# One Trainium2 core, recurrent attention and mixture of experts: a new order of work, 79 expert tiles, and shorter norm and routing steps

**Profile.** One profiled execution on the slowest core, in us unless ns is written; L12 is line 12 of the kernel. 1 busy time (PEld: TensorE's weight loads), 2 busy tenths in 40 slices (PEclk: granted clock), 3 DMA queues, 4 the chain that ended last, 5 costly groups with the idle time before them and its releaser, 6 DMA issues.

```text
span 929.8 us, 24239 instructions
## 1 busy us (share of the span) xinstructions
PE 812.7 (87%) x8068; PEld 592.9 (64%) x8069; DVE 484.6 (52%) x1464; ACT 489.5 (53%) x1153; POOL 554.2 (60%) x695
## 2 busy tenths in 40 slices
PE   3778989898988898989988767999999999999492
PEld 1345555555655555556555446999999999999441
DVE  3446877666766776676666442333333333233066
ACT  2345656555555565555544322566566656556237
POOL 4345577767776787677667661555555554555444
PEclk9988999989898999898888777999999999999797
DMA  4001102111120122111101632222222222222194
GB/s 157 12 26 41 35 26 60 59 44 34 54 65 28 51 53 65 36 42 53 48 25 30 206 96 55 72 69 66 69 69 66 60 68 68 54 64 58 56 351 136
DMA packets 70388, 63.44 MB, mean 68 GB/s; under 512 B 8066, under 2 KB 61704, under 8 KB 70176
## 3 DMA queue, kind: packets, MB, share of 16 engines
q1 hardware_dynamic: 60816, 44.99, 17.0%
q0 software_dynamic: 9216, 17.07, 5.7%
q10 hardware_dynamic: 272, 0.26, 0.1%
HBM read 38.75 MB, written 25.63 MB: 69 GB/s over the span
## 4 chain that ended last, share of the span: by engine, by line
PE 54%; POOL 11%; issue 8%; another core or an unknown queue 5%; DVE 5%; ACT 2%; DMA 2%; DVEq 1%; SPq 0%; POOLq 0%; ACTq 0%
PE psO L615 14%; PE psB L604 14%; PE psO L540 5%; POOL w_ring L937 5%; POOL dispatched_rows L957 3%; PE psB L484 3%; PE psP L331 2%; PE psB L442 2%; PE psO L496 2%; PE psP L412 2%; PE psP L595 2%; PE psB L474 1%; POOL K L926 1%; DVE f_stats L1322 1%
## 5 line engine op out<-in xcount | busy, mean ns | idle before, releaser
L981 POOL DMA_INDIRECT expert_results<-yw_all,rows x160 | 157.8, 986 | 158.4 <-ACT yw_all L854 127.8
L615 PEld LDWEIGHTS psO<-w_sb,hide 128*128 128x128 f32 x1280 | 155.1, 192 | 5.7 <-issue 1.7
L846 ACT ACTIVATE hide<-psB,w_ring 128x256 f32<-128x256 f32 x320 | 125.3, 474 | 61.3 <-PE psB L604 57.0
L615 PE MATMUL psO<-w_sb,hide 128*128 x1280 | 156.2, 275 | 0.6 <-ACT hide L846 0.5
L604 PE MATMUL psB<-x1T,w_ring 128*128 128x256 f32 x640 | 153.9, 384 | 0.4 <-DVE x1T L1274 0.4
L957 POOL DMA_INDIRECT dispatched_rows<-rows,slot x128 | 127.1, 993 | 40.3 <-issue 32.3
L604 PEld LDWEIGHTS psB<-x1T,w_ring 128*128 128x128 f32 x640 | 116.9, 193 | 14.1 <-issue 1.2
L937 POOL TENSOR_TENSOR w_ring<-w_ring,tot 128x128 f32<-128x128 f32 (+2 forms) x160 | 122.3, 786 | 0.0
L1287 DVE TENSOR_TENSOR K<-psO,b_sb 128x256 f32<-128x256 f32 x80 | 33.9, 424 | 169.0 <-PE psO L615 142.0
L924 POOL TENSOR_TENSOR tot<-tot 128x128 f32<-128x128 f32 (+4 forms) x80 | 22.2, 278 | 131.0 <-ACT tot L708 61.2
L854 ACT ACTIVATE yw_all<-K,rows 128x128 f32<-128x128 f32 x160 | 55.5, 394 | 77.7 <-issue 49.5
(11 more groups left out here) (175 smaller groups left out, 1345.6 us busy)
## 6 DMA issues: line engine op xcount, KB each, us to landing
rows<-dispatched_rows SPq DMA_DIRECT2D x80, 132.0 KB
w_sb<-expert_results SPq DMA_DIRECT2D x8, 1024.0 KB, 11.1
h_res<-in_hidden SPq DMA_DIRECT2D x16, 256.0 KB, 3.2
out<-w_sb SPq DMA_DIRECT2D x16, 256.0 KB, 2.3
hT<-in_hidden_t SPq DMA_DIRECT2D x15, 256.0 KB, 4.4
w_sb<-in_w SPq DMA_DIRECT2D x14, 256.0 KB
expert_results<-yw_all,rows POOLq DMA_INDIRECT x160
dispatched_rows<-pad_rows SPq DMA_DIRECT2D x17, 132.0 KB
```

The lines of the kernel that those rows point to most:

```text
L615: last = mm(psO[:, p, s * 128:(s + 1) * 128], hide[p][:, c, s * 128:(s + 1) * 128], w2_sb[:, bass.ds(e, 1), c, :].rearrange("p e c -> p (e ...
L846: last = A(hide[p][:, c, :], psB[:, 2 * p + c // 2, (c % 2) * ST:(c % 2 + 1) * ST], ACT.Relu, bias=w1b[i % W_RING][:, HIDDEN + c:HIDDEN + ...
L981: G.indirect_dma_start(back_dram[:, :], bass.IndirectOffsetOnAxis(row_in[i][:, s, AT_DEST:AT_DEST + 1].bitcast(u32), 0), yw[i][:, s, :], N ...
```

**Old kernel.**

| what | value |
|---|---|
| median of 3 runs | 932.88 us (932.26 to 935.96) |
| the profiled execution's own time | 931.71 us |
| its span | 929.8 us |
| TensorE busy | 812.7 us, 87% of the span |
| VectorE busy | 484.6 us, 52% |
| ScalarE busy | 489.5 us, 53% |
| GpSimd busy | 554.2 us, 60% |

**Task.**

```python
x = hidden                                            # (32, 256, 128)
# attention: token shift, five adaptive mixes, then a recurrence per head
o = jnp.swapaxes(oT, 0, 1)
mean, var = o.mean(-1, keepdims=True), o.var(-1, keepdims=True)
o = ((o - mean) * lax.rsqrt(var + EPS)).reshape(B_, T_, VD)
o = (o * gn_weight + gn_bias) * jax.nn.silu(g)
x = layernorm(x + o @ o_w.T)
# experts: one shared expert and the best 2 of 16 for each of 8192 tokens
logits = x_flat @ router_w + expert_bias
top_vals, top_idx = jax.lax.top_k(logits, TOP_K)
weights = jax.nn.softmax(top_vals, axis=-1)
for e in range(N_EXPERTS):
    y_e = ffn(x_flat, routed_w1[e], routed_b1[e], routed_w2[e], routed_b2[e])
    routed_out += comb[:, e:e + 1] * y_e
out = layernorm(x + shared_out + routed_out)
```

**Change tried.** The group norm's square goes to a buffer of its own, scaled by DV ** -0.5, with a 33rd element per head that holds epsilon, so that one sum gives the variance plus epsilon; the second VectorE operation is gone. The affine result is written to the PSUM bank O0 in place of SBUF, and waits until the placing of the unit before has been read from it. The routing is split in three parts that can stand apart in the order (top, chosen, seen); the conversion of the indices to floats is gone. The destination of each row is kept as an integer within the rows and is raised by a constant every second use of the buffer. The expert tiles are 79 (the bound on the number of tiles that can hold rows), while the table and the row loads stay at 80. The order of steps on TensorE, ScalarE, GpSimd and VectorE is new. Hunks that only declare buffers or set memory, and the expert loops of the engines beside TensorE and GpSimd, are left out.

```diff
@@ -27,7 +27,8 @@
 SUB = ST // 128
 RING = 8
 W_RING = 4
-ETILES = N * TOPK // ST + EXPERTS
+ETILES = (N * TOPK + EXPERTS * (ST - 1)) // ST
+TABLE = -(-ETILES // RING) * RING
 CAP = N + ST
 ROW = C + 4
 AT_W, AT_DEST = C, C + 1
...
@@ -130,8 +131,8 @@

         h_res = sb("h_res", [128, TILES, C])
         norm_work = w1_flat[:, 2 * VD:2 * VD + 4 * UT].rearrange("p (a t) -> p a t", t=UT)
-        o_norm, o_turned, o_aff, o_gated = (norm_work[:, i, :] for i in range(4))
-        o_sq = o_aff
+        o_norm, o_turned, _, o_gated = (norm_work[:, i, :] for i in range(4))
+        o_sq = sb("o_sq", [128, UT // DV, DV + 1])
         o_var, o_rstd = sb("o_var", [128, UT // DV]), sb("o_rstd", [128, UT // DV])
         z = sb("z", [128, TILES, C])
         stats = sb("stats", [128, TILES, 6])
...
@@ -215,7 +216,7 @@


         def pipeline(body):
-            for i in range(-3, UNITS + 4):
+            for i in range(-4, UNITS + 3):
                 def at(d, op, *args):
                     if 0 <= i + d < UNITS:
                         op(i + d, *args)
...
@@ -550,36 +551,36 @@
                     last.then_inc(sem("down_ps"))

             def body(at):
-                at(-1, c_attn)
-                at(1, b_level, 1)
-                at(1, b_level, 0)
-                at(2, a_adapt0)
-                at(-2, f_up, 3)
-                at(2, a_adapt1)
-                at(1, b_level, 2)
-                at(-2, f_down, 0)
-                at(2, a_mix_w_r)
-                at(1, b_level, 3)
-                at(-2, f_down, 1)
-                at(-1, c_turn)
-                at(2, a_decay_hid)
-                at(2, a_r)
-                at(1, b_level, 4)
-                at(-1, c_logits)
-                at(-1, f_up, 0)
-                at(2, a_w)
-                at(1, b_o_near)
-                at(2, a_mix_k_v)
-                at(1, b_k_tok)
-                at(-1, f_up, 1)
-                at(-1, c_place)
-                at(1, b_kv)
-                at(2, a_k)
-                at(2, a_mix_g)
-                at(-1, f_up, 2)
-                at(2, a_v)
-                at(1, b_o_far)
-                at(2, a_g)
+                at(0, f_up, 0)
+                at(2, b_o_near)
+                at(2, b_k_tok)
+                at(3, a_mix_k_v)
+                at(2, b_kv)
+                at(0, f_up, 1)
+                at(0, c_place)
+                at(3, a_k)
+                at(3, a_mix_g)
+                at(3, a_v)
+                at(0, f_up, 2)
+                at(2, b_o_far)
+                at(3, a_g)
+                at(1, c_attn)
+                at(3, b_level, 1)
+                at(3, b_level, 0)
+                at(4, a_adapt0)
+                at(0, f_up, 3)
+                at(4, a_adapt1)
+                at(3, b_level, 2)
+                at(0, f_down, 0)
+                at(4, a_mix_w_r)
+                at(3, b_level, 3)
+                at(0, f_down, 1)
+                at(1, c_turn)
+                at(4, a_decay_hid)
+                at(4, a_r)
+                at(1, c_logits)
+                at(3, b_level, 4)
+                at(4, a_w)

             pipeline(body)

...
@@ -619,12 +620,12 @@
             e_turn(0, 0)
             e_turn(1, 1)
             e_up(0, 0)
-            with pe.Fori(0, ETILES // RING - 1) as ring:
+            with pe.Fori(0, (ETILES - 1) // RING) as ring:
                 for i in range(RING):
                     e_turn(pe.snap(ring * RING + (i + 2)), (i + 2) % RING)
                     e_up(pe.snap(ring * RING + (i + 1)), (i + 1) % RING)
                     e_down(pe.snap(ring * RING + i), i)
-            for j in range(ETILES - RING, ETILES):
+            for j in range((ETILES - 1) // RING * RING, ETILES):
                 if j + 2 < ETILES:
                     e_turn(j + 2, (j + 2) % RING)
                 if j + 1 < ETILES:
...
@@ -761,13 +762,15 @@

             def c_sq(u):
                 done(act, "o_sb", u)
-                before(act, "o_gated", u)
-                act.nop(nofuse=True)
-                A(o_sq, o_sb[u % 2][:, :], ACT.Square).then_inc(sem("o_sq"))
+                before(act, "o_var", u)
+                act.nop(nofuse=True)
+                A(o_sq[:, :, 0:DV], o_sb[u % 2][:, :].rearrange("p (n v) -> p n v", v=DV), ACT.Square, scale=DV ** -0.5).then_inc(sem("o_sq"))

             def c_aff(u):
                 done(act, "o_turned", u)
-                A(o_aff[:, :], o_turned, ACT.Identity, bias=col("gn_b"), scale=col("gn_w")).then_inc(sem("o_aff"))
+                before(act, "place", u)
+                act.nop(nofuse=True)
+                A(O0, o_turned, ACT.Identity, bias=col("gn_b"), scale=col("gn_w")).then_inc(sem("o_aff"))

             def scattered(u, back):
                 if u >= back:
...
@@ -809,32 +812,32 @@
                 A(hid[:, c, :], O1, ACT.Relu, bias=col(f"shared_b1_{c}")).then_inc(sem(f"hid{c}"))

             def body(at):
-                at(1, a_decay)
-                at(-1, c_aff)
                 at(0, b_o)
-                at(-2, f_hid, 2)
                 at(1, a_g)
                 at(1, a_v)
                 at(2, a_adapt0)
                 at(-2, f_hid, 3)
+                at(2, a_adapt1a)
                 at(2, a_adapt1b)
-                at(2, a_adapt1a)
                 at(-1, c_x1)
                 at(0, c_sq)
                 at(-1, c_x1T)
                 at(2, a_decay_hid)
+                at(-1, c_logits)
                 at(2, a_r)
-                at(-1, c_logits)
                 at(2, a_w)
-                at(1, b_chunk_decay)
-                at(-1, c_rows1)
                 at(-1, f_hid, 0)
                 at(1, b_k_tok)
+                at(1, b_chunk_decay)
+                at(2, a_r_near)
                 at(-1, f_hid, 1)
-                at(2, a_r_near)
                 at(2, a_k)
+                at(-1, c_rows1)
                 at(2, a_k_near)
+                at(2, a_decay)
                 at(-1, c_top_exp)
+                at(0, c_aff)
+                at(-1, f_hid, 2)

             pipeline(body)

...
@@ -958,28 +960,33 @@
                                          rows[k][u % 2][:, j, :], None).then_inc(sem(f"scattered{u % 2}"), 16)

             def body(at):
-                at(-1, b_step, 4)
-                at(-2, c_o_rstd)
-                at(-4, c_scatter, 1)
-                at(-4, c_scatter, 2)
-                at(0, b_step, 0)
-                at(-4, c_scatter, 3)
-                at(0, b_step, 1)
-                at(-2, c_rstd)
-                at(0, b_step, 2)
-                at(-3, c_scatter, 0)
-                at(0, b_step, 3)
+                at(3, b_step, 3)
+                at(3, b_step, 4)
+                at(2, c_o_rstd)
+                at(0, c_scatter, 1)
+                at(0, c_scatter, 2)
+                at(4, b_step, 0)
+                at(0, c_scatter, 3)
+                at(4, b_step, 1)
+                at(2, c_rstd)
+                at(4, b_step, 2)
+                at(1, c_scatter, 0)

             pipeline(body)

+
+            def e_scatter(j, i):
+                pool.wait_ge(sem("e_yw"), j + 1)
+                pool.nop(nofuse=True)
+                for s in range(SUB):
+                    G.indirect_dma_start(back_dram[:, :], bass.IndirectOffsetOnAxis(row_in[i][:, s, AT_DEST:AT_DEST + 1].bitcast(u32), 0),
+                                         yw[i][:, s, :], None, bounds_check=TRASH - 1, oob_is_err=False).then_inc(sem(f"e_back{i // 2}"), 16)

             with pool.Fori(0, ETILES // RING) as ring:
                 for i in range(RING):
-                    pool.wait_ge(sem("e_yw"), ring * RING + (i + 1))
-                    pool.nop(nofuse=True)
-                    for s in range(SUB):
-                        G.indirect_dma_start(back_dram[:, :], bass.IndirectOffsetOnAxis(row_in[i][:, s, AT_DEST:AT_DEST + 1].bitcast(u32), 0),
-                                             yw[i][:, s, :], None, bounds_check=TRASH - 1, oob_is_err=False).then_inc(sem(f"e_back{i // 2}"), 16)
+                    e_scatter(pool.snap(ring * RING + i), i)
+            for j in range(ETILES // RING * RING, ETILES):
+                e_scatter(j, j % RING)


             def f_scales(u):
...
@@ -1009,7 +1016,9 @@
             dve.wait_ge(sem("v_mean"), 2)
             V.tensor_tensor(v_wc[:, :, :], v_wt, v_mean[:, :].unsqueeze(2).broadcast_to([C, NH, DV]), ALU.subtract).then_inc(sem("v_wc"))
             dve.wait_ge(sem("zeroed"), 1)
-            dve.wait_ge(sem("dest0"), 1)
+            dests = [r[:, :, :, AT_DEST].bitcast(i32) for r in rows_both]
+            for p in range(2):
+                V.tensor_scalar(dests[p], mat("token_no").rearrange("p (n k) -> p k n", k=TOPK), float(p * TOPK * UT), None, ALU.add)

             def a_delta(u):
                 dve.wait_ge(sem(f"h_in{u % 2}"), (u // 2 + 1) * 16)
...
@@ -1074,9 +1083,7 @@
                 done(dve, "o_sq", u)
                 before(dve, "o_rstd", u)
                 dve.nop(nofuse=True)
```

(160 more changed lines are left out.)

1 line of the change is left out of this document (removed).

**Predicted.** TensorE was taken as closest to setting the pace, busy 173 of 190 us in the attention stage. From 932.9 us, 3.8 (tile) and 6.4 (VectorE's operations and new order, 16 units) gave 922.7, say 923 us; range 908 to 935.

**Outcome.** Run time went down by 4.9%.

The changed kernel takes 887.28 us (median of 10 runs, 883.1 to 896.2) against 933.55 us for the kernel before in the same comparison (931.68 to 938.67). The ratio is 0.9513, 95% interval 0.9477 to 0.9548: 4.9% faster, about 46 us. The prediction said 923 us.

The account below looks back on a forecast made before the run.

Parts of the forecast that it names:

- The tile, 3.8 us, on the path: Expert stage: one expert tile fewer saves 3.8 us, all on the path, since TensorE is the bound there.
- VectorE's shorter operations, 0.1 us in a unit: Attention stage: removed variance operation, destination casts and smaller copies mostly fill VectorE's idle time; 0.1 us of a unit counted.
- The new order, 0.3 us in a unit, by shortening the wait of VectorE's state: Attention stage: TensorE's earlier K transposition and k-v product shorten VectorE's 2.4 us wait for the state's input; 0.3 us a unit.
- TensorE's work in a unit is the same, which caps this.: Attention stage: TensorE's unchanged work in a unit limits what the new order's 0.3 us term can gain.
- ScalarE's copy of the second rows ahead of GpSimd's first step, up to 0.62 us a unit lost: Attention stage, strongest opposing case: this copy between K and K_near costs 0.62 us in 16 units, 9.9 us; kernel 939 us.

**Why the prediction was wrong.**

The main cause of the 46 us is where TensorE's k-v product stands against GpSimd's indirect scatters. GpSimd issues four scatters in a row in each unit. With the old order the product fell into their middle, the semaphore that tells of it was raised 3.79 us after its last matmul, and everything behind it on TensorE, K's projection above all, was announced 1.2 to 3.3 us late too. With the new order the product is nearly over when the first scatter starts and is announced 1.08 us late, K 1.21 us. Two comparisons show it: the changed kernel with the product alone moved back behind the second shared group and the placing took 932.5 us where the kernel before, measured beside it, took 919.5 us (the whole change is 4.9% below the kernel before, this one 1.6% above); and with the rows stored by SyncE's plain DMAs in place of the scatters (at fixed places, so without the right output), the old and the new kernel took the same, 859.5 and 859.4 us, where the kernel before took 919.5 and 919.6 us beside them. TensorE was then busy for 187 to 188 of 190 us of the attention stage, against 173 in the kernel before.

Point by point:

- **The tile, 3.8 us, on the path.** Right: from the first up-matmul to the last down-matmul the expert stage is 3.7 us shorter (302.85 to 299.11 us).
- **VectorE's shorter operations, 0.1 us in a unit.** Undersized, and a term is missing. With all changed operations, 79 tiles and the old order a unit at full clock fell from 30.30 to 29.72 us, 0.58 us; the whole kernel gained 0.6%, tile included. The prediction gave no price to the affine result's move to PSUM. With it the first large multiplication of GpSimd, which runs beside VectorE's multiplication of that result, takes 1.50 us in place of 1.94, 0.44 us in each unit. How much of the 0.58 us this is was not shown by a run of its own; nor was what the shorter operations themselves are worth.
- **The new order, 0.3 us in a unit, by shortening the wait of VectorE's state.** This step failed. The place was right; the size was not, because the cause of the wait was taken wrongly: from 29.72 to 27.91 us, the order is worth 1.8 us of a unit at full clock. The prediction took the 2.42 us in which VectorE waited for the k-v product as time that TensorE needed to come to it. The product had been over since 256.84, and the state's step started at 260.73; the releaser was printed as "remote", which is to say that no instruction's end explains it. And ScalarE's copy of K, whose input was over at 257.42 and which feeds GpSimd's whole chain, started at 260.77: a wait of 3.4 us in each unit that was not looked at, though it was the longest total in the list of waits (37.1 us in 11 units).
- **"TensorE's work in a unit is the same, which caps this."** Wrong. The work is the same, but it does not cap the gain: TensorE was busy for only 173 of 190 us. Its projection of V waited for that copy of K and started after 1.72 us of idle time, so held signals came back to TensorE as idle time.
- **The clock was left out of the sum.** TensorE was idle less, and its clock fell less: 54.6 us at 1.2 GHz between about 130 and 460 us before, 13.7 us after. In the kernel before a unit with 6.8 us of the lower clock took 31.6 to 32.1 us against 30.3 us without. Mean units went from 31.48 to 28.36 us, 3.1 us, of which 2.4 us show at full clock and the other 0.7 us are the clock's. The kernel with the product moved back shows the same the other way: 29.88 us at full clock, 32.42 us in the mean. How long a unit is does not settle it alone: the old order with the changed operations had 61.4 us of the lower clock at 29.72 us a unit, the kernel before with four steps moved (K's transposition and the product earlier on TensorE, two copies on ScalarE) 20.5 us at 29.85 us. What of the stalls brings the clock down stays open.
- **ScalarE's copy of the second rows ahead of GpSimd's first step, up to 0.62 us a unit lost.** It did not land: GpSimd was then still issuing its last scatter, until 274.94 us, and started its first step at 275.26.

The sum that holds, by the two traces: the fourth k-v product starts 2.5 us earlier (126.3 in place of 128.8 us); from there to the last one, 12 units, it is 339.5 us in place of 378.7, 39.2 us less; the tile is 3.7 us; and 2.3 us come back between the last product and the expert stage and after it. Together 43.1 us, as in the two spans (929.8 and 886.7 us).

The Trainium skill bears on two of these readings. "TensorE: Matmul & The Clock Gate", section "The cost: per-tile semaphore tail", says that raising a semaphore at a matmul's end costs some 26 ns for each and that these raises come one after another. Where no scatter runs, the trace agrees: signals come 0.01 to 0.11 us after their group. The held ones are 0.75 to 3.85 us late, which that section does not account for; four that were held together in the kernel before came out 0.04 to 0.06 us apart (260.61, 260.67, 260.71 and 260.75). "DMA: Bandwidth & Descriptors", section "SWDGE vs HWDGE vs iDMA", says that DMAs issued from GpSimd have their descriptors written by GpSimd's cores into rings in SBUF, and that those of SyncE and ScalarE don't touch this path. It speaks of VectorE and GpSimd there, not of TensorE, but the plain stores, which held no signal, fit it.

What stays open is why TensorE's signals are held, and which. In the kernel before, the second shared group and the placing, which end 0.4 and 0.9 us after the first scatter's start and ahead of the product, were announced 0.01 us late. And a scatter beside a matmul is not enough: in the expert stage of the kernel before, where GpSimd issues two scatters for each tile, the last down-matmul of a tile ends 0.28 us after the start of a scatter, and until about 790 us its signal is 0.01 us late in 57 of 58 tiles; only after that do many come 1 to 3 us late. The profile's end of a matmul is worked out, not observed, so a signal raised late can't be told from a matmul that finished late, though TensorE went on to start later groups in the meantime (the third shared group at 258.40 us).

The runs tell the scatters as the cause in the attention stage, and that the size changes with the place in time. They don't tell whether the kind of matmul plays a part, or whether a plain DMA issued from GpSimd would do the same; neither was tried. Nor is it settled which moved steps make up the rest between the kernel before with five moved steps (the four above, and the logits ahead of the tree's last level; 0.9699 of before) and the whole change (0.9513, in another comparison).

**What to carry to other kernels.**

When the profile says that a wait was ended by "remote", compare the end of the matmuls that should have ended it with the start of the waiter: here 3.3 us of a 30 us unit stood between them, and a new order won 1.8 us of the unit at full clock. In this attention stage, indirect DMAs issued by GpSimd cost more than their own 1 us each. Look for that in your own trace, since in most of this kernel's expert stage they did not; where it shows, put matmul groups that others wait for ahead of them, or store with SyncE's plain DMAs where the addresses allow it (6.5% below the kernel before here, in a run that fixed the addresses and so gave up the right output). Price the clock too: of the 3.1 us by which a mean unit got shorter here, 0.7 us were the clock's. And when a result moves between SBUF and PSUM, look at what the other engines run beside its reader.

**What the runs showed of the hardware that was not expected.**

- While GpSimd issued row scatters in the attention stage (1 us each, in runs of two or four), TensorE's semaphore signals came up to 3.85 us after their matmuls; those of VectorE and ScalarE in the stretch shown came within 0.02 us. Without scatters none of the attention stage's groups was over 0.11 us late.
- The hold is not over with the reordering. The signal of the tree's fourth level, which falls beside a pair of scatters, is 2.04 us late before and 1.98 us after, and GpSimd's next step waits for it; with plain stores it is 0.11 us. That of the second level is 0.10 us late before, 0.86 us in the changed kernel and 2.15 us with four or five steps moved. A unit of the changed kernel with plain stores is 1.9 us shorter; how much of that is the hold and how much GpSimd's own 8 us of issuing was not parted.
- Small shifts count: with the product ending 0.56 us after the first scatter's start a unit took 29.85 us, with 0.38 us it took 28.45 us. The only edit between them was one step of 0.4 us moved ahead on TensorE.
- GpSimd's largest multiplication took 1.94 us beside VectorE's multiplication of two SBUF inputs and 1.50 us where one of them was in PSUM. With plain stores and the old operations VectorE's starts second and pays instead: GpSimd's takes 1.50 us and VectorE's 1.46 us in place of 0.75.
- In the changed kernel held signals came out one at a time, 0.73 to 0.76 us apart (271.02, 271.75, 272.51, 273.27 us); in the kernel before four came within 0.15 us, 0.85 us after the last scatter's end.
